# A graph network and a graph ODE on eight cores: a wide spread of c_n, X0's split moved, and a new order of work in the second product

## The chip, the cores and the metric

One Trainium2 chip, all eight of its cores. Each core runs the same program on its own share; the time is that of the slowest core, in microseconds on the device. A core has TensorE (PE; its weight loads are PEld), VectorE (DVE), ScalarE (ACT), GpSimd (POOL) and SyncE (SP), which issues most DMAs. They run their own queues in order and meet through semaphores.

## The reference

x is (16, 512, 128): 16 batches, 512 nodes, 128 features. adj is (512, 512). All in float32.

```python
# graph network
A_norm = A + eye;  deg = A_norm.sum(0) + A_norm.sum(1) - diag(A_norm)
A_hat = A_norm * dinv[:, None] * dinv[None, :]          # dinv = rsqrt(deg)
h = relu(batchnorm(einsum('nm,bmd->bnd', A_hat, x).reshape(-1, d) @ W1.T + b1))
gnn = batchnorm(h @ W2.T + b2)                           # over all batches and nodes
x = layernorm(x + gnn)
# graph ODE: 8 Euler steps with dt = 1/8
h = x @ fc_in_w.T + fc_in_b;  w_eff = w * clip(d, 0, 1) @ w.T
h = h + dt * (sigmoid(alpha) * 0.5 * (adj @ h - h) + h @ w_eff - h + x)   # 8 times
out = layernorm(x + h)
```

## The kernel before

Batch norm runs over all batches, so every core computes the graph network for all 16 batches, and the ODE for its own two. The eight Euler steps are one polynomial: with P the matrix of one step over the nodes and R that over the features, the result is a sum of powers of P times x times a matrix G_j, and the kernel makes P, its square P2 and the G_j once.

Products are made in float32r passes: a float32 operand is split into a high part, `..._hi`, and the rest, `..._lo`, and `split_mm` (L993) adds three passes, hi·hi, hi·lo and lo·hi. Some products are left as plain float32 matmuls, which appear as two records each. Nodes are four tiles of 128 (T = 4), the hidden layer two halves of 128 (FH = 2), f = 0 and 1.

The stages, with core 0's times:

- Start, to 17.8 us. SP loads vectors, the four row tiles of adj transposed (`A_T`), x[0] and, once adj has landed, the rest. TensorE runs a few idle products on a tile of zeros (`wake_clock`, L1023). The vector c_n (0.0625 times the sigmoid of alpha) is split and spread to a row over all partitions by eight 128-column passes (`spread`, L1016 and L1017), later scaled into `c_row`. VectorE adds two tiles to `A_sum` (L703), TensorE transposes it and tiles 2 and 3 (L1100), VectorE reduces the row sums (L708) to `deg` (L714), ScalarE the column sums; then dinv, `Ah_hi` and `Ah_lo` (L721, L726). X0's high and low part (L718, L723) are VectorE's, between these. GpSimd adds the identity to the diagonal blocks of `A_T` (L366). TensorE then makes batch 0's aggregate (`aggregate_first`) and spreads dinv over `bank[5]`.
- Aggregation, to 85 us: for each batch, 12 passes for A_hat times x and 2 x 3 for W1, with the making of P, P2's operands and G on ScalarE, VectorE and GpSimd alongside.
- Batch norm 1, to 89 us, with part of the square P2 on TensorE.
- Projection, 89 to 115 us: h @ W2, in eight pairs of batches, `project(j)`, j = 0..7, tiles e = 0 and 1 of a pair. ScalarE applies relu in place to `zT` (L574), both tiles and one half f at a time for the middle pairs, and writes `h_hi` of the second tile's half 1 (`h_high`, L578). VectorE writes `h_hi` and `h_lo` of the second tile's half 0 (L842, L845) and `h_lo` of half 1 (L847), and takes the batch-norm statistics of each finished tile from its bank (`o_stats`, L823). In a middle pair the first tile is two plain float32 products (L1164), the second six split passes; in pairs 0 and 7 both tiles are one plain product (L1173) and three passes. A pair writes the two banks of the pair two before it, so TensorE waits for their statistics: `pe.wait_ge(o_read, 2 * (j - 1))` at the head of `project(j)`. The order of each engine's queue is written out by hand.
- Batch norm 2 and the rest of the square, then the first layer norm, 118 to 127 us: y is transposed back (L1188), VectorE adds x (L876), takes statistics, writes x1 (`x_normalize`, L900) and its low part (L907); GpSimd writes the low parts of P2 (L427), which wait for P2's store, the third also for `x_scaled`.
- The ODE's products, to 167 us, nearly all TensorE, and the second layer norm with the stores: ScalarE normalizes tiles 0 to 2 (L654), VectorE the last (L980); SP stores three tiles and one half, ScalarE's queue the other half.

Of the kernel before, what the change touches and what calls it, by code (L numbers as in the profile page):

```python
# [24 lines left out]
P = 128  # L25
# [20 lines left out]
def gnn_core(nc, x, adj_t, adj, vectors, weights, out):  # L46
# [12 lines left out]
    with ExitStack() as ctx:  # L59
# [110 lines left out]
        center = at("center", 85.5, [P, P], F32R)  # L170
        g_tmp = at("g_tmp", 87.5, [P, 2, STEPS, D])
# [20 lines left out]
        def sem(name):  # L192
# [18 lines left out]
            "al_ready", "c_ready", "c_row_mm", "c_row_ready"))  # L211
        Pn_scaled, PT_scaled, c_d_ready, eye_scaled = (sem(n) for n in (
# [30 lines left out]
        y_mom, y_sd, y_norm, out_act, out_dve = (sem(n) for n in ("y_mom", "y_sd", "y_norm", "out_act", "out_dve"))  # L243
# [48 lines left out]
        def relu_count(j, f, to):  # L292

            before = 0 if j == 0 else 2 * j + 2
            return before + f + 1 + (FH * (to - 1) if j in (0, PAIRS - 1) else 0)


        SPLIT_PAIRS = range(1, PAIRS - 1)

# [39 lines left out]
        def _(pool):  # L339
# [18 lines left out]
            for t in range(T):  # L358
# [36 lines left out]
            for b in range(B - 2):  # L395
# [17 lines left out]
                for m in G_ADDS.get(b, ()):  # L413
                    if m == 0:
# [6 lines left out]
            pool.tensor_scalar(W2_32[:], w2_raw, 1.0, 1.0, ALU.mult, ALU.mult).then_inc(W2_32_ready, 1)  # L421
            pool.tensor_tensor(h_lo[(PAIRS - 1) % SLOTS][:, 1], zT[:, 0, B - 1],
                               h_hi[(PAIRS - 1) % SLOTS][:, 1].bitcast(F32), ALU.subtract).wait_op(
                                   h_hi0, PAIRS + 2, GE).then_inc(h_lo0_last, 1)
# [7 lines left out]
            pool.wait_ge(x_scaled, 1)  # L432
# [4 lines left out]
        def _(act):  # L437
# [144 lines left out]
            for b in range(2):  # L582
                for f in range(FH):
                    relu(0, f, b, b + 1)
            for j in range(1, PAIRS):
                if j == PAIRS - 1:
                    act.wait_ge(z_stored, FH * B)
                    for b in range(2):
                        for f in range(FH):
                            relu(j, f, b, b + 1)  # L590
                    break
                for f in range(FH):
                    relu(j, f, 0, 2)
# [6 lines left out]
                if j in SPLIT_PAIRS:  # L600
                    h_high(j)
# [56 lines left out]
            for t in range(T):  # L658
                act.activation(rs_y[:, 0, t], mv_y[:, t, :, 1], ACT.Sqrt, bias=eps).wait_op(
                    y_mom, t + 1, GE).then_inc(y_sd, 1)  # L660
                if t:

                    for b in range(OWN):
# [6 lines left out]
        def _(dve):  # L670
            links = [0]

            def linked(instruction):
# [14 lines left out]
                dve_link, n, GE).then_inc(c_ready, 1)  # L688

# [21 lines left out]
            for part in range(3):  # L711
# [5 lines left out]
            dve.wait_ge(*x_arrived(0))  # L717
            dve.tensor_copy(X_hi[:, 0], x_tile(0)).then_inc(X0_hi_ready, 1)  # L718
# [4 lines left out]
            dve.tensor_tensor(X_lo[:, 0], x_tile(0), X_hi[:, 0].bitcast(F32), ALU.subtract).wait_op(  # L723
                X0_hi_ready, 1, GE).then_inc(X0_split, 1)
            for t in range(T):
# [3 lines left out]
            n = linked(dve.tensor_copy(dinv_hi, dinv).wait_op(dinv_ready, 1, GE))  # L729
# [101 lines left out]
            for j in range(1, PAIRS):  # L831
# [520 lines left out]
```

## Time and profile before

| | us |
|---|---|
| median of 3 runs | 173.09 (172.95 to 173.1) |
| the profiled execution | 173.5 |
| its span, slowest core (core 0) | 172.0 |
| fastest core (core 5) | 170.3 |
| TensorE busy | 162.2 (94%) |
| VectorE busy | 115.1 (67%) |
| ScalarE busy | 105.7 (61%) |
| GpSimd busy | 64.3 (37%) |
| chain that ended last: TensorE, VectorE, DMA, ScalarE | 80%, 12%, 3%, 2% |

The profile is one execution, and its times are from the span's first instruction. Busy shares are means over stages with different limits. A matmul's record lasts longer than its place in the queue, since matmuls are pipelined: 512 columns have a record of 0.39 us and follow each other every 0.23. In the same way VectorE's and ScalarE's records overlap by about 0.1 us. "Idle before" in brackets names what ended the wait.

### The profile page before, as it was taken

Reading aid. Unit: us, or ns where it says so; the run is one execution under the profiler, and the core shown is the slowest. Engines: PE = TensorE matmul, PEld = TensorE weight load, DVE = VectorE, ACT = ScalarE, POOL = GpSimd, SP = SyncE. Lnnn points to the kernel's source line nnn. Section 1 sums busy time; section 2 is a strip of 40 time slices with the busy share of each in tenths; the row PEclk is TensorE's granted clock in tenths of the full one; section 3 lists DMA queues with packets and bytes.
Section 4 is the critical chain, followed back from the end, with each engine's and each line's share of the span. In section 5 each row is a group of like instructions: output and inputs, shape, how many; then the busy total and the mean of one; then the engine's idle time right before and its main releaser. Section 6 shows DMA issues by size and latency. Waiting matters only on the chain.

```text
span 172.0 us, 2458 instructions; the slowest of 8 cores (170.3 to 172.0 us)
## 1 busy us (share of the span) xinstructions
PE 162.2 (94%) x804; PEld 131.2 (76%) x804; DVE 115.1 (67%) x244; ACT 105.7 (61%) x227; POOL 64.3 (37%) x68
## 2 busy tenths in 40 slices
PE   4999999999999999999999999999989999999980
PEld 3876788788888888888666655668669889999980
DVE  2379889799777787668966999958994123211263
ACT  5538459989968888766489999907842123201142
POOL 6150229988888888795500000143410000000000
PEclk9999999999999999999999999999999999999999
DMA  6669522222124100000000000000000000000003
GB/s 101 218 155 306 168 67 63 61 61 61 61 65 136 49 0 2 0 4 0 0 0 0 0 0 0 6 0 0 0 0 0 4 0 0 0 4 0 0 11 111
DMA packets 4043, 7.36 MB, mean 43 GB/s; under 512 B 448, under 2 KB 1216, under 8 KB 3904
## 3 DMA queue, kind: packets, MB, share of 16 engines
q1 hardware_dynamic: 3888, 7.15, 15.2%
q8 instruction: 6, 0.10, 0.2%
q10 hardware_dynamic: 144, 0.07, 0.1%
q14 instruction: 5, 0.04, 0.1%
HBM read 6.69 MB, written 0.52 MB: 42 GB/s over the span
## 4 chain that ended last, share of the span: by engine, by line
PE 80%; DVE 12%; DMA 3%; ACT 2%; issue 1%; SPq 0%; DVEq 0%; ACTq 0%
PE banks L993 66%; PE banks L1164 6%; DMA A_T<-adj_t 3%; PE banks L1173 2%; PE banks L1100 2%; DVE Ah_lo L726 2%; DVE x L900 1%; DVE x_lo L907 1%; PE banks L1067 1%; DVE st_y L971 1%; DVE st_x L882 1%; ACT zT L574 1%; DVE small L807 1%; PE banks L1209 1%; PE banks L1211 1%
## 5 line engine op out<-in xcount | busy, mean ns | idle before, releaser
L993 PE MATMUL banks<-Ah_hi,X_hi 128*128 128x512 f32 x60 | 23.6, 394 | 0.0
L993 PE MATMUL banks<-Ah_lo,X_hi 128*128 128x512 f32 x60 | 23.4, 390 | 0.0
L993 PE MATMUL banks<-Ah_hi,X_lo 128*128 128x512 f32 x60 | 23.4, 390 | 0.0
L574 ACT ACTIVATE zT<-zT,small 128x1024 f32<-128x1024 f32 (+1 forms) x20 | 19.9, 1056 | 0.4 <-DVE small L817 0.4
L369 POOL TENSOR_TENSOR X_lo<-X_ring,X_hi 128x512 fp32r<-128x512 f32 x12 | 16.0, 1335 | 10.4 <-ACT X_hi L446 10.4
L766 DVE TENSOR_TENSOR ag_lo<-ag,ag_hi 128x512 fp32r<-128x512 f32 x15 | 17.3, 1153 | 3.7 <-ACT ag_hi L480 2.6
L770 DVE BATCH_NORM_STATS2 st<-zT 128x6 f32<-128x512 f32 x28 | 19.0, 681 | 0.0
L487 ACT ACTIVATE zT<-banks 128x512 f32<-128x512 f32 x32 | 17.4, 588 | 2.5 <-DVE st L780 2.4
L480 ACT ACTIVATE ag_hi<-ag 128x512 fp32r<-128x512 f32 x15 | 9.5, 633 | 12.6 <-DVE ag L762 12.6
L762 DVE TENSOR_TENSOR ag<-banks,dinv_row 128x512 f32<-128x512 f32 x16 | 11.0, 688 | 8.9 <-PE banks L993 8.9
L949 DVE TENSOR_TENSOR V_lo<-banks,V_hi 128x256 fp32r<-128x256 f32 x12 | 4.7, 423 | 15.6 <-ACT V_hi L647 15.6
L647 ACT ACTIVATE V_hi<-banks 128x256 fp32r<-128x256 f32 x12 | 4.4, 383 | 16.1 <-PE banks L993 16.1
L993 PE MATMUL banks<-V_hi,P_hi 128*128 128x256 f32 x48 | 13.6, 283 | 0.0
L993 PE MATMUL banks<-V_hi,P_lo 128*128 128x256 f32 x48 | 13.6, 283 | 0.0
L993 PE MATMUL banks<-V_lo,P_hi 128*128 128x256 f32 x48 | 13.6, 283 | 0.0
L993 PEld LDWEIGHTS banks<-Ah_hi,X_hi 128*128 128x128 f32 x60 | 11.3, 188 | 2.6 <-POOL X_lo L369 0.2
L993 PEld LDWEIGHTS banks<-Ah_lo,X_hi 128*128 128x128 f32 x60 | 11.3, 188 | 2.4
L993 PEld LDWEIGHTS banks<-Ah_hi,X_lo 128*128 128x128 f32 x60 | 11.3, 188 | 2.1
L391 POOL TENSOR_TENSOR G<-G,g_tmp 128x384 f32<-128x384 f32 (+3 forms) x15 | 12.7, 869 | 0.3
L823 DVE BATCH_NORM_STATS2 st<-banks 128x6 f32<-128x512 f32 x16 | 11.1, 693 | 1.7 <-PE banks L993 1.7
L993 PE MATMUL banks<-ag_lo,W_hi 128*128 128x512 f32 x30 | 11.8, 393 | 0.0
L993 PE MATMUL banks<-ag_hi,W_hi 128*128 128x512 f32 x30 | 11.8, 393 | 0.0
(222 smaller groups left out, 432.8 us busy)
## 6 DMA issues: line engine op xcount, KB each, us to landing
X_ring<-x SPq DMA_DIRECT2D x14, 256.0 KB, 2.9
A_T<-adj_t SPq DMA_DIRECT2D x4, 256.0 KB, 5.6
A_n<-adj SPq DMA_DIRECT2D x1, 1024.0 KB, 8.9
X_own<-x SPq DMA_DIRECT2D x2, 256.0 KB, 4.1
out<-y_out SPq DMA_DIRECT2D x3, 128.0 KB, 1.8
raw<-weights SPq DMA_DIRECT2D x1, 320.0 KB, 4.7
vec<-vectors SPq DMA_DIRECT2D x1, 73.5 KB, 2.0
out<-y_out ACTq DMA_DIRECT2D x1, 64.0 KB, 1.8
```

The source lines that it names most:

```text
L369: pool.tensor_tensor(X_lo[:, b % 2], x_tile(b), X_hi[:, b % 2].bitcast(F32), ALU.subtract).wait_op(X_hi_ready, b, GE).then_inc(X_split, 1)
L391: added = pool.tensor_tensor(G_32[:, slots], G_32[:, slots], g_tmp[:, m % 2, slots], ALU.add)
L480: act.activation(ag_hi[:, b % 2], ag_32[:, b % 2], ACT.Copy).wait_op(ag32_ready, b + 1, GE).then_inc(ag_hi_ready, 1)
L487: act.activation(zT[:, f, b], z_bank(b, f), ACT.Copy).wait_op(z_done, FH * b + f + 1, GE).then_inc(z_stored, 1)
L574: act.activation(z, z, ACT.Relu, bias=t1[:, f:f + 1], scale=s1[:, f:f + 1]).then_inc(h_ready, 1)
L762: dve.tensor_tensor(ag_32[:, b % 2], bank[b % 2], dinv_row[:], ALU.mult).wait_op(agg_done, b + 1, GE).then_inc(ag32_ready, 1)
L766: dve.tensor_tensor(ag_lo[:, b % 2], ag_32[:, b % 2], ag_hi[:, b % 2].bitcast(F32), ALU.subtract).wait_op(ag_hi_ready, b + 1, GE).then_inc ...
L770: return dve.bn_stats(st1[:, f, b], zT[:, f, b]).wait_op(z_stored, FH * b + f + 1, GE)
L823: dve.bn_stats(st2[:, 2 * j + e], o_bank(j, e)).wait_op(o_done, 2 * j + e + 1, GE).then_inc(o_read, 1)
L949: dve.tensor_tensor(V_lo[:, i % 2, t], v_cols(i, t).rearrange("p (b d) -> p b d", d=D), V_hi[:, i % 2, t].bitcast(F32), ALU.subtract).wait_op(
L993: done = pe.matmul(dst, w, m, start=begin, stop=end, skip_group_check=shared)
L1164: last = pe.matmul(o_bank(j, e), W2_32[:, f], zT[:, f, 2 * j], start=f == 0, stop=f == FH - 1).wait_op(h_ready, relu_count(j, f, 2), GE)
```

## The change

It does the following.

- c_n: two VectorE products write identity times c_n's high and low part into a wide tile `c_eye`, and two 512-column passes with `ones` replace the eight passes of `spread`. One more wake pass stands behind `r_power(1)`.
- X0: its high part goes to ScalarE, behind the column sums, its low part to GpSimd, ahead of the last addition of the diagonal. dinv's split moves between the first `Ah_lo` tiles, and its spread into `aggregate_first`, before the products of tile 3.
- Projection: in the middle pairs ScalarE's relu takes half 1 first, then `h_high`, then half 0; pair 0 takes half 1 first too. Pairs 2, 4 and 6 (`THREE_SPLIT`) split half 0 of their first tile as well, which VectorE does; the last pair's second tile splits half 1. `h_lo` of half 1 goes from VectorE to GpSimd, behind the pair's last subtraction on VectorE. VectorE's queue for a pair is now all copies, all subtractions, then both statistics.
- The third P2 low part waits for x1's split instead of `x_scaled`; VectorE's moments of the second batch follow both x1 low parts; `p2_times_x(0)` waits for each P2 part by itself.
- Tail: VectorE normalizes one tile of T - 2, and ScalarE one less.

```diff
@@ relu order, and which tiles split half 0
+            if j == 0:
+                return FH - f + FH * (to - 1)
+            if j < PAIRS - 1:
+                return before + FH - f
+            return before + f + 1 + FH * (to - 1)
+        THREE_SPLIT = (2, 4, 6)
+        def f0_tiles(j):
+            return (0, 1) if j in (0, PAIRS - 1) or j in THREE_SPLIT else (1,)
...
@@ gpsimd
+                if t == T - 1:
+                    pool.tensor_tensor(X_lo[:, 0], x_tile(0), X_hi[:, 0].bitcast(F32), ALU.subtract).wait_op(
+                        X0_hi_ready, 1, GE).then_inc(X0_split, 1)
                 pool.tensor_tensor(diag, diag, ident[:], ALU.add).then_inc(eye_added, 1)
...
+            for j in SPLIT_PAIRS:
+                pool.wait_ge(h_lo0, f0_count(j, 1))
+                pool.tensor_tensor(h_lo[j % SLOTS][:, 2], zT[:, 1, 2 * j + 1], h_hi[j % SLOTS][:, 2].bitcast(F32),
+                                   ALU.subtract).wait_op(h_hi1, j, GE).then_inc(h_lo1, 1)
...
             p2_low(1)
-            pool.wait_ge(x_scaled, 1)
+            pool.wait_ge(x1_split[0], 2)
             p2_low(2)
@@ scalar
+            act.activation(X_hi[:, 0], x_tile(0), ACT.Copy).wait_op(*x_arrived(0), GE).then_inc(X0_hi_ready, 1)
             act.activation(sd, deg, ACT.Sqrt).wait_op(deg_ready, 1, GE).then_inc(sd_ready, 1)
...
-                for f in range(FH):
-                    relu(j, f, 0, 2)
+                relu(j, 1, 0, 2)
...
-                if j in SPLIT_PAIRS:
-                    h_high(j)
+                h_high(j)
+                relu(j, 0, 0, 2)
...
+                    if t == T - 1:
+                        act.wait_ge(out_half, 1)
+                    for b in range(OWN - (t == T - 1)):
@@ vector
+            c_diagonal(0, c_n_hi)
+            c_diagonal(1, c_n_lo)
...
-            dve.wait_ge(*x_arrived(0))
-            dve.tensor_copy(X_hi[:, 0], x_tile(0)).then_inc(X0_hi_ready, 1)
...
-            dve.tensor_tensor(X_lo[:, 0], x_tile(0), X_hi[:, 0].bitcast(F32), ALU.subtract).wait_op(
-                X0_hi_ready, 1, GE).then_inc(X0_split, 1)
...
+            ah_low(0)
+            n = linked(dve.tensor_copy(dinv_hi, dinv))
+            ah_low(1)
             dve.tensor_tensor(dinv_lo, dinv, dinv_hi.bitcast(F32), ALU.subtract).wait_op(
                 dve_link, n, GE).then_inc(dinv_ready, 1)
+            for t in range(2, T):
+                ah_low(t)
...
-                dve.tensor_copy(hi[:, 1], z[:, 1]).wait_op(h_ready, relu_count(j, 0, 2), GE).then_inc(h_hi0, 1)
+                for e in f0_tiles(j):
+                    dve.tensor_copy(hi[:, e], z[:, e]).wait_op(h_ready, relu_count(j, 0, 2), GE).then_inc(h_hi0, 1)
+                for e in f0_tiles(j):
+                    dve.tensor_tensor(lo[:, e], z[:, e], hi[:, e].bitcast(F32), ALU.subtract).wait_op(
+                        h_hi0, f0_count(j, e), GE).then_inc(h_lo0, 1)
                 if j >= 2:
                     o_stats(j - 2, 1)
-                dve.tensor_tensor(lo[:, 1], z[:, 1], hi[:, 1].bitcast(F32), ALU.subtract).wait_op(
-                    h_hi0, j + 2, GE).then_inc(h_lo0, 1)
-                dve.tensor_tensor(h_lo[j % SLOTS][:, 2], zT[:, 1, 2 * j + 1], h_hi[j % SLOTS][:, 2].bitcast(F32),
-                                  ALU.subtract).wait_op(h_hi1, j - SPLIT_PAIRS[0] + 1, GE).then_inc(h_lo1, 1)
                 o_stats(j - 1, 0)
...
             x1_low(0, 0)
-            n = x_moments(1, range(0, 1))
             x1_low(0, 1)
-            n += x_moments(1, range(1, T))
+            n = x_moments(1, range(T))
...
+            dve.tensor_scalar(y_out[:, T - 2, 1], y_cols(T - 2, 1), mv_y[:, T - 2, 1, 0:1], rs_y[:, 1, T - 2, 1:2],
+                              ALU.subtract, ALU.mult).wait_op(y_norm, T - 1, GE).then_inc(out_half, 1)
@@ tensor
+                pe.wait_ge(dinv_ready, 2)
+                spread(bank[5], dinv_hi, dinv_lo, range(T)).then_inc(dinv_row_mm, 1)
                 product(3, True, X_hi, Ah_hi, Ah_hi_ready, 3)
...
-            spread(bank[3], c_n_hi, c_n_lo, range(T)).then_inc(c_row_mm, 1)
+            for part in range(2):
+                last = pe.matmul(bank[3], ones[:], c_eye[:, part].rearrange("p t n -> p (t n)"), start=part == 0,
+                                 stop=part == 1).wait_op(c_eye_ready, part + 1, GE)
+            last.then_inc(c_row_mm, 1)
             r_power(1)
+            wake_clock(1)
...
-                    if j in SPLIT_PAIRS and e == 0:
+                    if e not in f0_tiles(j):
...
+                    if b == 0:
+                        pe.wait_ge(P2_ready, t + 1)
...
-            pe.wait_ge(P2_ready, T)
             p2_times_x(0)
```

## Rows read from the trace of the kernel before

**Rows 1.** All cores: span and mean granted clock of TensorE.

```profile
core 0: 172.0 us, clock 0.999
...
core 5: 170.3 us, clock 1.000
```

**Rows 2.** Timeline, TensorE, cores 0 and 5: start, us, line, tiles, count, idle.

```profile
8.35 1.08 PE L1100 MATMUL banks<-ident,A_sum 128*128 128x128 f32 x4 [0.22 <-DVE A_sum L703]
...
7.70 0.63 PE L1100 MATMUL banks<-ident,A_sum 128*128 128x128 f32 x4
```

**Rows 3.** Chain of waits of core 0: start, us, what ended last.

```profile
96.19 1.72 PE banks L1164 x4
97.90 1.38 PE banks L993 x6
...
121.17 2.04 DVE x L900 x4
...
124.08 1.40 DVE x_lo L907
```

**Rows 4.** Timeline of VectorE, core 5, start.

```profile
10.96 0.48 DVE L721 TENSOR_SCALAR Ah_hi<-A_T,small 128x512 fp32r<-128x512 f32 x1
11.36 0.68 DVE L723 TENSOR_TENSOR X_lo<-X_ring,X_hi 128x512 fp32r<-128x512 f32 x1
11.96 2.73 DVE L726 SCALAR_TENSOR_TENSOR Ah_lo<-A_T,small,Ah_hi 128x512 fp32r<-128x512 f32 x4
```

**Rows 5.** Timeline of GpSimd, core 5, start: the four diagonal additions.

```profile
8.73 1.70 POOL L366 TENSOR_TENSOR A_T<-A_T,ident 128x128 f32<-128x128 f32 x4
```

**Rows 6.** Timeline of ScalarE, core 0, first pairs of the projection.

```profile
87.46 5.20 ACT L574 ACTIVATE zT<-zT,small 128x512 f32<-128x512 f32 x6 [0.40 <-DVE small L817]
92.69 0.63 ACT L578 ACTIVATE h_hi<-zT 128x512 fp32r<-128x512 f32 x1
93.22 2.36 ACT L574 ACTIVATE zT<-zT,small 128x1024 f32<-128x1024 f32 x2
```

**Rows 7.** Timeline of VectorE, core 0, pair 2 of the projection.

```profile
94.57 0.41 DVE L842 CAST h_hi<-zT 128x512 fp32r<-128x512 f32 x1
94.89 0.69 DVE L823 BATCH_NORM_STATS2 st<-banks 128x6 f32<-128x512 f32 x1
95.50 0.67 DVE L845 TENSOR_TENSOR h_lo<-zT,h_hi 128x512 fp32r<-128x512 f32 x1
```

**Rows 8.** Timeline of VectorE, core 0, first layer norm.

```profile
123.47 0.41 DVE L907 TENSOR_TENSOR x_lo<-x,x_hi 128x256 fp32r<-128x256 f32 x1
...
127.65 1.11 DVE L900 TENSOR_SCALAR x<-xy,small,rs_x 128x128 f32<-128x128 f32 x4
```

**Rows 9.** Timeline of GpSimd, core 0, first layer norm.

```profile
121.32 1.30 POOL L427 TENSOR_TENSOR P_lo<-P,P_hi 128x512 fp32r<-128x512 f32 x1 [1.02 <-DVE rs_x L894]
123.90 1.29 POOL L427 TENSOR_TENSOR P_lo<-P,P_hi 128x512 fp32r<-128x512 f32 x1 [1.28 <-ACT P L530]
```

**Rows 10.** Timeline of TensorE, core 0, first layer norm.

```profile
123.36 0.63 PE L1203 MATMUL banks<-ident,x 128*128 128x128 f32 x4 [0.40 <-DVE x L900]
...
126.80 0.36 PE L993 MATMUL banks<-G_hi,x1T_hi 128*128 128x256 f32 x1 [0.54 <-DVE x1T_lo L911]
```

**Rows 11.** Timeline of ScalarE, core 0, first layer norm.

```profile
124.03 0.60 ACT L622 ACTIVATE x1T_hi<-banks 128x512 fp32r<-128x512 f32 x1 [0.21 <-PE banks L1203]
```

**Rows 12.** Timeline of all engines, core 0, tail.

```profile
168.48 0.79 ACT L654 ACTIVATE y_out<-banks,rs_y 128x128 f32<-128x128 f32 x2
...
169.76 0.39 SPq L335 DMA_DIRECT2D out<-y_out  x1
```

**Rows 13.** Stretches, cores 1 and 3: sum, busy of each engine, PEclk, DMA, GB/s.

```profile
166.78:169.10 2.32, 0.00 (x0) 0.00 (x0) 1.79 (x9) 1.75 (x6) 0.00 (x0) 1.00 0.33 113
169.30:171.60 2.30, 0.00 (x0) 0.00 (x0) 0.00 (x0) 0.00 (x0) 0.00 (x0) 0.50 0.36 114
...
165.66:170.40 4.74, 0.00 (x0) 0.00 (x0) 1.84 (x9) 1.75 (x6) 0.00 (x0) 1.00 0.34 111
```

More of the change, by code:

```diff
@@ L242, in gnn_core @@
         V_mm, V_hi_ready, V_split = sem("V_mm"), sem("V_hi_ready"), sem("V_split")
[L243 removed]
+        y_mom, y_sd, y_norm, out_act, out_dve, out_half = (sem(n) for n in (
+            "y_mom", "y_sd", "y_norm", "out_act", "out_dve", "out_half"))
         block = ctx.enter_context(nc.Block())
@@ L294, in relu_count, with f0_count @@
             before = 0 if j == 0 else 2 * j + 2
-            return before + f + 1 + (FH * (to - 1) if j in (0, PAIRS - 1) else 0)
-        SPLIT_PAIRS = range(1, PAIRS - 1)
+            if j == 0:
[3 more added lines that the diff above has]
+            return before + f + 1 + FH * (to - 1)
+        SPLIT_PAIRS = range(1, PAIRS - 1)
+        THREE_SPLIT = (2, 4, 6)
+        def f0_tiles(j):
+            return (0, 1) if j in (0, PAIRS - 1) or j in THREE_SPLIT else (1,)
+        def f0_count(j, e):
+            return sum(len(f0_tiles(i)) for i in range(j)) + f0_tiles(j).index(e) + 1
         F_FROM, PN_FROM, PT_FROM = 4, 4, 5
@@ L582, in _ @@
             for b in range(2):
-                for f in range(FH):
+                for f in reversed(range(FH)):
                     relu(0, f, b, b + 1)
@@ L590, in _ @@
                             relu(j, f, b, b + 1)
+                    act.wait_ge(o_done, 2 * (j - SLOTS + 1))
+                    h_high(j)
                     break
-                for f in range(FH):
-                    relu(j, f, 0, 2)
+                relu(j, 1, 0, 2)
                 if j == SLOTS - 1:
@@ L688, in _, with c_diagonal @@
                 dve_link, n, GE).then_inc(c_ready, 1)
+            def c_diagonal(part, values):
+                dve.tensor_tensor(c_eye[:, part], ident[:].rearrange("p (t n) -> p t n", t=1).broadcast_to([P, T, P]),
+                                  values.bitcast(F32).rearrange("p (t n) -> p t n", n=1).broadcast_to([P, T, P]),
+                                  ALU.mult).wait_op(c_ready, 1, GE).then_inc(c_eye_ready, 1)
+            c_diagonal(0, c_n_hi)
+            c_diagonal(1, c_n_lo)
             def r_powers(k):
@@ L722, in _, with ah_low @@
                 dinv_ready, 1, GE).then_inc(Ah0_hi_ready, 1)
-            dve.tensor_tensor(X_lo[:, 0], x_tile(0), X_hi[:, 0].bitcast(F32), ALU.subtract).wait_op(
-                X0_hi_ready, 1, GE).then_inc(X0_split, 1)
-            for t in range(T):
+            def ah_low(t):
                 dve.scalar_tensor_tensor(out=Ah_lo[:, t], in0=A_T[:, t], scalar=dinv[:, t:t + 1],
@@ L857, in _ @@
                 o_stats(PAIRS - 2, e)
+            dve.tensor_tensor(h_lo[(PAIRS - 1) % SLOTS][:, 2], zT[:, 1, B - 1],
+                              h_hi[(PAIRS - 1) % SLOTS][:, 2].bitcast(F32), ALU.subtract).wait_op(
+                                  h_hi1, PAIRS - 1, GE).then_inc(h_lo1, 1)
             for e in range(2):
@@ L1120, in _ @@
             aggregate_first()
-            pe.wait_ge(dinv_ready, 2)
-            spread(bank[5], dinv_hi, dinv_lo, range(T)).then_inc(dinv_row_mm, 1)
             for b in range(1, B):
@@ L1157, in project @@
                     singly = j in (0, PAIRS - 1)
-                    n0 = j + 2 if not singly else (0 if j == 0 else PAIRS) + e + 1
-                    lo0 = (h_lo0_last, 1) if j == PAIRS - 1 and e else (h_lo0, n0)
+                    lo0 = None
+                    if e in f0_tiles(j):
+                        n0 = f0_count(j, e)
+                        lo0 = (h_lo0_last, 1) if j == PAIRS - 1 and e else (h_lo0, n0)
                     first_half = (o_bank(j, e), W2_hi[:, 0], W2_lo[:, 0], h_hi[j % SLOTS][:, e], h_lo[j % SLOTS][:, e])
-                    if j in SPLIT_PAIRS and e == 0:
-                        for f in range(FH):
-                            last = pe.matmul(o_bank(j, e), W2_32[:, f], zT[:, f, 2 * j], start=f == 0,
-                                             stop=f == FH - 1).wait_op(h_ready, relu_count(j, f, 2), GE)
-                    elif j in SPLIT_PAIRS:
+                    if e not in f0_tiles(j):
+                        for f in reversed(range(FH)):
+                            last = pe.matmul(o_bank(j, e), W2_32[:, f], zT[:, f, 2 * j], start=f == FH - 1,
+                                             stop=f == 0).wait_op(h_ready, relu_count(j, f, 2), GE)
+                    elif e and j:
                         n1 = j - SPLIT_PAIRS[0] + 1
```

10 lines of the change are left out of this document (5 added, 5 removed).

## The prediction

> **What bounds the kernel now.** I read the table of all cores first, since the time is that of the slowest [rows 1]: core 0 with 172.0 us, core 5 the fastest with 170.3; of the eight, three lie near the first and five near the last. The start splits them [rows 2]: core 0's first transpose starts 0.65 us later (its DMA), and the same four transposes then take 1.08 us there and 0.63 on core 5. The reader should see the two levels of TensorE's clock, 1.2 and 2.4 GHz. Of the 1.7 us between the cores about 1.0 is left for the cold transposes. Then I read the chain of waits [rows 3]. From 17.8 us on it is nearly all TensorE; the places where another engine ends last are the start, the batch-norm turns, the first layer norm (VectorE's x at 121.17, x_lo at 124.08) and the tail. So an edit pays only where TensorE waits, or where it takes passes off TensorE; and a new wait in the projection stage (89 to 114 us), where TensorE has none, costs its full length.
>
> **The change part by part.** All times are of the profiled execution: 173.5 us for a span of 172.0, 1.5 us around it. The median of the runs shown is 173.09, 0.4 lower; I carry the change over to that.
>
> *Start.* The eight 128-column passes of c_n become two of 512, fed by two VectorE products in a stretch where VectorE waits for TensorE and then for a DMA. TensorE afterwards waits for A_sum anyway (0.22 us idle on core 0 [rows 2]), so the passes themselves are worth nothing; were that cover gone, the extra wake pass would cost one cold pass, twice the 0.23 us that six warm ones in 1.38 give [rows 3], 0.46. What they may do is keep TensorE denser, so that fewer cores enter the transposes cold. Bounds: 0 and the whole 1.0 of the slow cores; I take -0.5, halfway, since no row shows which it is nearer.
>
> Moving X0 takes 0.60 us (0.68 with its overlap [rows 4]) out of VectorE ahead of the four Ah_lo. But GpSimd now makes X_lo, in 1.29 us (the same form and size [rows 9]), between the third and the fourth addition of its diagonal: on core 5 three of the four additions from 8.73 end near 10.0 [rows 5], a little earlier if r_low(1) comes earlier, so X_lo would hold 9.8 to 11.1, and the fourth addition another 0.45. VectorE's Ah_hi is due at 10.96 [rows 4]. What happens when such operations meet, the trace shows: the second x_lo of the layer norm takes 1.40 us on the chain [rows 3], where its sister took 0.41 [rows 8], and ends just after GpSimd's P_lo, 123.90 + 1.29 [rows 9]. So Ah_hi waits until about 11.1 and Ah_lo until GpSimd's addition is done, 11.1 + 0.40 + 0.45 = 11.95, against 11.96 before [rows 4]. Gain 0. TensorE's dinv passes, moved forward, gain nothing while VectorE brings ag_32 no earlier. Bounds: -0.6 without a collision, +0.3 if the tiny reciprocal waits too; I take 0, since the row nearest in kind is the blocked x_lo. The Trainium skill (SBUF — State Buffer, "SBUF: two separate sides") says that VectorE with two SBUF inputs and GpSimd hold one port pair by turns, each for a whole instruction; the x_lo row agrees, and by that rule the move gives 0, without it -0.6. SP's wait for X_lo ahead of the load of x[4] is met at 11.1 instead of 12.04 (11.36 + 0.68 [rows 4]), so SP loses nothing.
>
> *Projection.* Products: pairs 2, 4 and 6 exchange one plain fp32 product for three split passes. A pair now takes 1.72 (two fp32 products, four records) + 1.38 (six passes) [rows 3]; one fp32 product is 0.86, three passes 0.69, so 0.17 less per pair, and 0.17 for the last tile: 4 x 0.17 = -0.7. ScalarE's work per pair is the same, VectorE's falls.
>
> The order is what costs. ScalarE's relu now runs the second half first, then the copy h_hi, then the first half. From [rows 6]: four short relus are (5.20 - 2.36) / 4 = 0.71 apart, a long one 1.13 (ending 1.23 after its start), a copy 0.54 (0.63). So: short relus 87.46 to 90.30; pair 1: second half, copy (from 91.55), first half 92.09 to 93.31; pair 2: second half from 93.22, copy from 94.48, first half 95.02 to 96.24. Before, this relu ended at 93.22 + 1.23 = 94.45. VectorE's queue for pair 2 begins with a wait for just this relu, and its statistics of the first pair's second tile, o_stats(0,1), have moved behind the copies and subtractions of pair 2: two copies 0.33 apart and two subtractions 0.61 apart [rows 7] take 96.27 to 98.15, the statistics 0.69 more: 98.84. TensorE may begin pair 2 only when these have been read (o_read: pair 2 writes the banks of pair 0). Before, they ran from 94.89 to 95.58 [rows 7] and TensorE began pair 2 at 96.19 on the chain, without a wait [rows 3]. Now it is done with pair 1 at about 96.3 (GpSimd's h_lo, 94.5 + 1.29, holds its last pass by 0.2) and stands until 98.9: 2.6 us idle where there was none, a start 2.8 to 2.9 us later. Queued behind that wait are all products that follow; TensorE has no other work there. Afterwards the same test passes: the statistics for pair 4 end at 104.7, TensorE comes at 104.9; ScalarE and VectorE run ahead of it, but nothing is caught up, since TensorE itself is the bound. Stage: +2.9 - 0.7 = +2.2, bounds +1.8 and +2.5, from the 0.2 us by which each end of the idle time may move.
>
> *Layer norm.* GpSimd's P2 low parts 2 and 3 now wait for x1_split. They ran in the middle of VectorE's x and x_lo [rows 9]: four x took 2.04 on the chain [rows 3], 1.11 without GpSimd [rows 8]; x_lo 1.40 against 0.41. VectorE wins 1.9 us, TensorE not all of it. Its transposes start at 122.8, when its own passes end, instead of 123.36 behind 0.40 idle [rows 10]; four transposes (0.44) and eight passes of 0.23 bring it to 125.1. ScalarE's x1T_hi has 0.21 idle ahead of it [rows 11], so it can end 0.2 earlier, at 124.4, and VectorE's x1T_lo 0.67 later, at 125.1. The next passes start near 125.2 instead of 126.80 [rows 10]: -1.6. Bounds -0.9 (the two idle times of rows 10 alone, 0.40 + 0.54) and -1.7. The moved low parts now run 123.3 to 125.9; the first is wanted twelve 256-column and six 512-column passes after 125.2, 12 x 0.115 + 6 x 0.23 = 2.8 us. Were GpSimd 2 us later, TensorE would wait for them.
>
> *Tail.* ScalarE normalizes one tile less, of two in 0.79 us, ahead of the third store [rows 12], VectorE does it while ScalarE takes the root, and SP issues the last store 0.2 us earlier than 169.76 [rows 12]. -0.2; bounds -0.35 and 0, since ScalarE's own last store does not move.
>
> *Clock in the new gap.* 2.6 us without a matmul have no like in mid-kernel before. At the end two cores lie about it [rows 13]: core 1's granted clock is 1.00 for 2.32 us after its last matmul and 0.50 from there on, core 3's still 1.00 after 4.74. So it may fall to 1.2 GHz on some cores and not on others. Fallen, each pass costs double. Bounds 0 and +2: core 0 runs at half rate from its first passes to after 9 us [rows 2], and each 4 us at half rate lose 2. For a core that falls I take +1.5, as part of the low stretch may lie in the gap itself. The Trainium skill (TensorE: Matmul & The Clock Gate, "HAM oscillation — how this bites in real kernels") says that waits between bursts of matmuls send the array back to its low clock; core 1 agrees, core 3 does not within its span.
>
> The sum. Every core: 0 + 2.2 - 1.6 - 0.2 = +0.4. Without a fall the slowest core is 172.0 + 0.4 - 0.5 = 171.9. With falls on some, a core that started warm comes to 170.3 + 0.4 + 1.5 = 172.2, with core 0's late DMA to 172.9, one that started cold to 173.9; I take 173.0, that is +1.0.
>
> **The rivals.** (1) The gap without a fall of the clock: 171.9 in the profile, -0.1, so 173.0. For it: core 3 [rows 13]. Against: there are eight cores and the slowest counts. (2) On the other side, the shared port at the start: if Ah_hi and Ah_lo do not wait for GpSimd, VectorE's 0.6 us reach TensorE's first W1 products in full, 171.9 - 0.6 = 171.3, so 172.4. It decides where GpSimd's X_lo ends before Ah_hi is due, 10.96 on core 5 [rows 4]. Against: the blocked x_lo; and it shows only if the clock holds. (3) The gap does not arise, because the wait on o_read is met in time, and the change does what it says: -0.7 - 0.2 (pair 0 starts earlier) - 1.6 - 0.2 - 0.5 = -3.2, so 169.9. Against: the order of three queues, which leaves no other path; o_stats(0,1) would have to run 2.6 us ahead of its place.
>
> **How the numbers follow.** Gap with a fallen clock: 0.60, 173.1 + 1.0 = 174.1, own range 173.3 to 175.3. Gap, clock holds: 0.22, 172.5 to 173.5. Port rival: 0.10, about 172.4. No gap: 0.08, about 169.9. About 0.2% (0.35 us) is what a measurement of this kernel can tell from no change. Slower: 0.95 of the first and a fifth of the second, 0.61. Same: the rest of the first, half of the second, some of the third, 0.16. Faster: 0.23. The range leaves out the last case and the ends of the others: 172.3 to 175.3.
>
> **What would show it.** Right: in TensorE's timeline an idle time of over 2 us near 96 to 99, ended by VectorE's statistics of the projection; pairs of 2.9 and 3.1 us behind it; VectorE's four x in 1.1 us and next to no idle TensorE ahead of the passes behind them; a granted clock of 0.5 on some cores behind the gap. Wrong: no idle time before pair 2; Ah_lo 0.6 us earlier against A_sum; three cold starts of eight as before; P2 low parts that hold TensorE.

## The result, and the profile after

The changed kernel takes 174.23 us (median of 11 runs, lowest 174.04) against 173.10 for the kernel before: a ratio of 1.0077, 95% interval 1.0049 to 1.0106. It is slower by 1.1 us, where 1.0 was forecast. Two of the 11 runs took about 191 us, with cores of one die at a granted clock down to 0.83; without them the median is 174.16, and the differences from 174.23 below would be 0.07 smaller. Its profiled execution took 174.6 us for a span of 173.1.

The table of all cores of the changed kernel (span, mean granted clock), which answers to [rows 1]:

```profile
core 0: 172.1 us, clock 0.984
...
core 2: 170.6 us, clock 0.999
core 3: 173.1 us, clock 0.974
...
core 6: 170.4 us, clock 1.000
```

Before, two groups of cores were told apart by their start. Now the first four transposes take 0.60 to 0.74 us on all eight cores, none the 1.08 of [rows 2], and the groups are cores 2 and 6 with a full clock, five cores at 0.984 to 0.990 whose spans are about 1.5 us longer, and core 3 at 0.974. The page's slices say when (the granted clock in tenths, 40 slices of 4.3 us, core 3): in the kernel before the clock's row is 9 throughout.

```profile
PE   4979999999999999999997699999999999999990
...
PEclk9999999999999999999999569999999999999997
```

The hole in TensorE's row and the low clock right behind it lie at 91 to 104 us. The chain of waits of core 6, which kept its clock, shows what made the hole (start, us, what ended last):

```profile
92.76 1.24 ACT zT L598
94.00 0.02 issue
94.02 0.76 DVE h_hi L881 x2
94.78 0.07 DVE h_lo L883
94.86 0.45 issue
95.30 0.68 DVE h_lo L883
95.99 0.62 DVE st L861
96.61 0.14 issue
96.74 1.10 PE banks L1221 x2
```

In [rows 3] the chain ran through TensorE alone here. Now it leaves it for ScalarE's relu of half 0, VectorE's two copies, two subtractions and the statistics. TensorE's timeline on the same core says the same from its side:

```profile
93.74 0.51 PE L1035 MATMUL banks<-h_lo,W_hi 128*128 128x512 f32 x1 [0.17 <-POOL h_lo L443]
96.74 1.10 PE L1221 MATMUL banks<-zT,W 128*128 128x512 f32 x2 [2.50 <-DVE st L861]
```

That is 2.50 us idle, ended by the statistics of the projection, and 0.17 by GpSimd's h_lo just ahead. Reckoned from the first relu, pair 2 starts at 96.74 - 85.20 = 11.54 us; in the kernel before at 96.03 - 87.46 = 8.57 (the relu of [rows 6]). It is 2.97 later.

Three cores in the same stretches (length, each engine's busy time as PE, PEld, DVE, ACT, POOL, then the granted clock, the DMA share and GB/s): first core 0, then core 3, then core 6, each from just after the gap.

```profile
96.80:99.70 2.90, 2.77 (x8) 1.93 (x9) 2.87 (x5) 2.87 (x4) 1.75 (x2) 0.76 0.00 0
99.90:102.90 3.00, 3.00 (x9) 1.84 (x8) 2.57 (x5) 2.54 (x4) 0.87 (x2) 0.70 0.00 0
...
96.80:99.70 2.90, 2.90 (x5) 1.67 (x6) 2.10 (x4) 2.87 (x5) 1.75 (x2) 0.50 0.00 0
99.90:102.90 3.00, 3.00 (x8) 2.20 (x7) 2.87 (x6) 1.25 (x2) 0.17 (x1) 0.54 0.00 0
...
96.80:99.70 2.90, 2.90 (x11) 2.08 (x12) 2.78 (x5) 2.87 (x4) 1.75 (x2) 1.00 0.00 0
```

On core 3 TensorE works at 1.2 GHz right behind the gap, on core 0 it falls a little later, on core 6 it stays at 2.4 GHz. The last pass of the projection starts 29.34 us after the first relu on core 6, 30.90 on core 0 and 32.17 on core 3: the fall costs 1.6 us on a core like core 0 and 2.8 on core 3.

The layer norm is where the change gains. Timeline of core 0, the engines VectorE, TensorE and GpSimd in turn (start, us, line, operation), which answers to [rows 8 to 10]:

```profile
122.98 1.11 DVE L941 TENSOR_SCALAR x<-xy,small,rs_x 128x128 f32<-128x128 f32 x4
124.34 0.87 DVE L948 TENSOR_TENSOR x_lo<-x,x_hi 128x256 fp32r<-128x256 f32 x2
...
124.69 0.60 PE L1251 MATMUL banks<-ident,x 128*128 128x128 f32 x4
127.07 0.36 PE L1035 MATMUL banks<-G_hi,x1T_hi 128*128 128x256 f32 x1
...
125.36 2.54 POOL L450 TENSOR_TENSOR P_lo<-P,P_hi 128x512 fp32r<-128x512 f32 x2 [3.18 <-DVE x_lo L948]
```

The four x take 1.11 us and both x_lo together 0.87; neither product of TensorE has idle time ahead of it any more. From the transposes of y to the second batch's transposes the stage takes 14.80 us, 16.42 before, on all eight cores within 0.02: -1.62.

### The profile page after: what moved, and what is told of

The parts are those of the page before. It is cut to its first block, busy times and chain, and to the rows that moved or that the text cites. A ratio compares the mean times of both kernels' runs of the same rounds, so it can differ in the third digit from the quotient of the medians.

```text
span 173.1 us, 2475 instructions; the slowest of 8 cores (170.4 to 173.1 us)
## 1 busy us (share of the span) xinstructions
PE 162.0 (94%) x803; PEld 131.1 (76%) x803; DVE 115.0 (66%) x246; ACT 106.8 (62%) x228; POOL 73.6 (43%) x75
## 4 chain that ended last, share of the span: by engine, by line
PE 80%; DVE 10%; ACT 5%; issue 2%; POOL 1%; DVEq 0%; POOLq 0%; ACTq 0%
PE banks L1035 67%; ACT zT L598 4%; PE banks L1221 3%; PE banks L1212 2%; PE banks L1065 2%; DVE Ah_lo L760 2%; PE banks L1257 1%; PE banks L1259 1%; PE banks L1263 1%; PE banks L1112 1%; DVE st_y L1011 1%; DVE small L745 1%; PE banks L1236 1%; DVE small L845 1%; ACT rs_y L684 1%
## 5 line engine op out<-in xcount | busy, mean ns | idle before, releaser
L443 POOL TENSOR_TENSOR h_lo<-zT,h_hi 128x512 fp32r<-128x512 f32 x6 | 7.7, 1284 | 22.1 <-DVE h_lo L883 22.1
L1035 PE MATMUL banks<-h_hi,W_hi 128*128 128x512 f32 x20 | 12.3, 614 | 0.0
```

Source lines behind the costliest of these rows:

```text
L443: pool.tensor_tensor(h_lo[j % SLOTS][:, 2], zT[:, 1, 2 * j + 1], h_hi[j % SLOTS][:, 2].bitcast(F32), ALU.subtract).wait_op(h_hi1, j, GE).t ...
L1035: done = pe.matmul(dst, w, m, start=begin, stop=end, skip_group_check=shared)
```

## The experiments

Times are medians beside runs of the kernel before on the same chip (173.13 to 173.24); ratios stand with their 95% interval. The theory was the prediction's: VectorE's statistics, put behind copies that wait for a late relu, open the gap, and the gap lets the clock fall.

**The projection put back as before**, all else as changed. The edit in short:

```diff
-                relu(j, 1, 0, 2)
+                for f in range(FH):
+                    relu(j, f, 0, 2)
...
-                for e in f0_tiles(j):
-                    dve.tensor_copy(hi[:, e], z[:, e]).wait_op(h_ready, relu_count(j, 0, 2), GE).then_inc(h_hi0, 1)
-                for e in f0_tiles(j):
-                    dve.tensor_tensor(lo[:, e], z[:, e], hi[:, e].bitcast(F32), ALU.subtract).wait_op(
-                        h_hi0, f0_count(j, e), GE).then_inc(h_lo0, 1)
+                dve.tensor_copy(hi[:, 1], z[:, 1]).wait_op(h_ready, relu_count(j, 0, 2), GE).then_inc(h_hi0, 1)
                 if j >= 2:
                     o_stats(j - 2, 1)
+                dve.tensor_tensor(lo[:, 1], z[:, 1], hi[:, 1].bitcast(F32), ALU.subtract).wait_op(
+                    h_hi0, j + 2, GE).then_inc(h_lo0, 1)
+                dve.tensor_tensor(h_lo[j % SLOTS][:, 2], zT[:, 1, 2 * j + 1], h_hi[j % SLOTS][:, 2].bitcast(F32),
+                                  ALU.subtract).wait_op(h_hi1, j - SPLIT_PAIRS[0] + 1, GE).then_inc(h_lo1, 1)
                 o_stats(j - 1, 0)
```

> The changed kernel with the projection stage put back as before: order of relu, products, subtractions and statistics on all engines. Start, layer norm and tail stay changed. Theory (the projection holds the whole loss): its stage takes 24.8 us again, no clock falls, and the other parts keep their gains, about -0.4 at the start, -1.6 in the layer norm, -0.1 in the tail: 174.2 - 2.5 - 1.5 = 170.2, or 2.9 below the kernel before. Rival (the start's or the layer norm's edits only shift waits and part of the loss is theirs): above 171.5.

Measured: 170.26 us, ratio 0.9838 (0.9806 to 0.9870), 2.9 below the kernel before. The stage from the first relu to the last pass takes 26.95 us, as before (26.94). So the whole loss, and more, sits in the projection: 174.23 - 170.26 = 3.97 us.

**The gap filled with idle products**, which keeps the late start of pair 2 and takes away TensorE's idleness alone:

```diff
+                if j == 2:
+                    for _ in range(10):
+                        pe.matmul(bank[2], Pn_hi[:, 0, 0:P], PT_hi[:, 0], start=True, stop=True)
                 if j >= 2:
                     pe.wait_ge(o_read, 2 * (j - 1))
```

> The changed kernel with ten idle products of 512 columns (10 x 0.23 = 2.3 us) into an unused bank ahead of pair 2's wait on o_read, so that TensorE works through the gap without gaining anything. Theory (the idle time lets the clock fall): pair 2 starts at the same place, 9.5 us after the stage's start, no granted clock of 0.5 follows, and the time is 174.2 - 1.5 = 172.7, the spans of all cores within 0.6 us of 170.6. Rival (the clock falls for another reason, such as the denser stages before it): still 0.5 on several cores near 96 us, and 174.2. Second rival (the fall costs nothing on the chain): clock full, time unchanged.

Measured: 172.79 us, ratio 0.9977 (0.9965 to 0.9988). Core 0 in the gap and in pair 2 behind it:

```profile
93.90:96.90 3.00, 2.79 (x11) 1.99 (x11) 2.67 (x6) 2.97 (x4) 0.56 (x2) 1.00 0.00 0
96.96:99.98 3.02, 3.02 (x12) 2.15 (x12) 2.85 (x5) 2.99 (x5) 1.87 (x2) 1.00 0.00 0
```

TensorE is busy where it stood, the granted clock stays at 1.00 behind it, and no core of the eight shows 0.5 between its start and its last products; their spans lie between 170.5 and 171.0. The stage takes 29.34 us, to the hundredth what it takes on core 6 of the changed kernel. So the 3.97 us split in two: 174.23 - 172.79 = 1.44 is the fallen clock, shown by useless work that makes the kernel faster, and 172.79 - 170.26 = 2.53 the late start.

**Statistics first**: in the changed kernel, VectorE's queue alone is mended.

```diff
+                if j >= 2:
+                    o_stats(j - 2, 1)
                 for e in f0_tiles(j):
                     dve.tensor_copy(hi[:, e], z[:, e]).wait_op(h_ready, relu_count(j, 0, 2), GE).then_inc(h_hi0, 1)
...
-                if j >= 2:
-                    o_stats(j - 2, 1)
                 o_stats(j - 1, 0)
```

> The changed kernel, but VectorE takes the statistics of pair j-2's second tile ahead of the copies and subtractions of pair j. Theory (order): in the changed kernel these statistics stand behind copies that wait for the late relu of half 0, so TensorE starts pair 2 3.05 us later than before (9.50 against 6.45 us after the stage's start) and six of eight cores then run 3.4 us or more at half clock, about 1.5 us of loss. With the statistics first the wait on o_read is met; what is late next is h_lo of pair 2's first tile (about 0.45 us) and GpSimd's h_lo (about 0.6 us). The stage then takes 25.3 us instead of 27.3, no clock falls, and the time is 174.2 - 2.0 - 1.5 = 170.7. Rival (GpSimd): its 1.29 us per h_lo sets the pace, the place of the statistics is worth under 0.5, and the time stays at 173.7 or above.

Measured: 171.22 us, ratio 0.9883 (0.9864 to 0.9901): -3.0 against the changed kernel instead of -3.5. No clock falls. Of the wait on o_read ahead of pair 2 nothing is left; what is late next is GpSimd, as its timeline and TensorE's show on core 1:

```profile
96.46 1.28 POOL L443 TENSOR_TENSOR h_lo<-zT,h_hi 128x512 fp32r<-128x512 f32 x1 [2.44 <-DVE h_lo L885]
...
97.80 0.50 PE L1035 MATMUL banks<-h_lo,W_hi 128*128 128x512 f32 x1 [0.38 <-POOL h_lo L443]
```

GpSimd can start only after VectorE's second subtraction and then takes 1.28 us; TensorE's last pass of pair 2 waits for it. The stage takes 27.98 us on core 0. The rival is refuted as the main cause, but not wholly wrong: with the late relu GpSimd's h_lo does hold passes.

**Relu of half 0 first again**, with VectorE's new order left in place:

```diff
             if j < PAIRS - 1:
-                return before + FH - f
+                return before + f + 1
...
-                relu(j, 1, 0, 2)
+                for f in range(FH):
+                    relu(j, f, 0, 2)
...
                 h_high(j)
-                relu(j, 0, 0, 2)
```

> The changed kernel, but ScalarE's relu of the middle pairs takes half 0 first again, and the high part of half 1 follows both halves. VectorE's new order stays. Theory (late relu plus statistics behind the subtractions): half 0 of pair 2 is ready 1.8 us earlier, so the statistics end 1.8 us earlier and pair 2 starts 7.7 us after the stage's start (9.5 in the changed kernel, 6.45 before), with about 1.2 us idle. If the clock holds over that, 174.2 - 1.8 - 1.5 = 170.9; if it falls, 172.4. Rival (the relu order does not matter, the statistics would be late anyway): 9.5 as before and 174.2.

Measured: 170.81 us, ratio 0.9884 (0.9835 to 0.9932). TensorE on core 1, and the clock in the gap and behind it:

```profile
95.20 1.10 PE L1221 MATMUL banks<-zT,W 128*128 128x512 f32 x2 [1.17 <-DVE st L861]
...
93.90:95.10 1.20, 0.13 (x1) 0.00 (x0) 1.20 (x3) 1.20 (x2) 0.51 (x1) 1.00 0.00 0
95.20:98.20 3.00, 3.00 (x11) 2.15 (x12) 2.84 (x5) 2.97 (x5) 1.65 (x2) 1.00 0.00 0
```

The gap is 1.17 us, as expected 1.2, still ended by the statistics, and over it the clock holds on all eight cores. So both edits of the order are needed for the whole gap, and each alone still delays the stage.

**Both orders mended**, which keeps every other part of the change:

> The changed kernel with both orders mended: statistics of pair j-2 ahead of the copies and relu of the middle pairs with half 0 first. Three split tiles, h_lo of half 1 on GpSimd, start, layer norm and tail stay as changed. Theory (only the order cost; the three-pass tiles are worth 0.16 a pair): no idle time in the projection, its stage takes 24.8 - 0.6 = 24.2 us, and the time is that of the projection as before less 0.6: 169.7. Rival (GpSimd's h_lo at 1.29 us each, or VectorE's four extra operations, hold passes of TensorE): stage 24.8 or more, 170.3 or above.

Measured: 169.73 us, ratio 0.9806 (0.9781 to 0.9831), 3.5 below the kernel before: the fastest of all. TensorE's first product of pair 2 on core 0 follows without idle time, and GpSimd's h_lo ends (94.48 + 1.30 = 95.78) before its pass at 96.47:

```profile
93.53 0.39 PE L1035 MATMUL banks<-h_lo,W_hi 128*128 128x512 f32 x1
93.76 1.02 PE L1221 MATMUL banks<-zT,W 128*128 128x512 f32 x2
...
96.47 0.39 PE L1035 MATMUL banks<-h_lo,W_hi 128*128 128x512 f32 x1
...
94.48 1.30 POOL L443 TENSOR_TENSOR h_lo<-zT,h_hi 128x512 fp32r<-128x512 f32 x1 [1.96 <-DVE h_lo L885]
```

Now the stage can be set out from all runs, from the first relu to the start of the last pass, on a core whose clock held:

| kernel | us | against both mended |
|---|---|---|
| before (core 0) | 26.94 | +0.69 |
| both orders mended (core 0) | 26.25 | 0 |
| half 0 first, statistics behind (core 0) | 27.59 | +1.34 |
| statistics first, relu of half 0 late (core 0) | 27.98 | +1.73 |
| changed (core 6) | 29.34 | +3.09 |

The two orders cost 1.34 and 1.73 alone and 3.09 together: the sums agree, but the places do not. With the statistics behind, and in the changed kernel, nearly all is lost ahead of pair 2, which starts 1.32 (core 1) and 3.07 us (core 6) later than with both mended. With the relu late, it starts 0.42 later on core 1; 1.20 are lost by the end of pair 2, and about 0.5 in the last pair, where TensorE waits for the statistics once more. That the costs add is thus measured, but no mechanism is shown for it. The 0.69 is what the kernel before lacks against both mended in this stage, the four three-pass tiles above all, forecast at 0.7; h_lo on GpSimd, in the same difference, was not taken apart.

**The P2 low parts alone**, on the kernel before:

```diff
             p2_low(1)
-            pool.wait_ge(x_scaled, 1)
+            pool.wait_ge(x1_split[0], 2)
             p2_low(2)
```

> The kernel before with one line changed: GpSimd's third P2 low part waits for the split of x1 instead of x_scaled, nothing else. Theory (GpSimd's low parts block VectorE's x and x_lo): four x take 1.1 us instead of 2.04, x_lo 0.41 instead of 1.40, TensorE's idle times in the layer norm go, -1.6: 171.5. Rival (the order of the moments of the second batch is needed too): about -0.9, 172.2, with VectorE's moments between the two x_lo still ahead of x1T_lo. Second rival (P2's low parts come late and TensorE waits for them): no gain, 173.1.

Measured: 171.46 us, ratio 0.9891 (0.9873 to 0.9909). On core 1, VectorE and GpSimd:

```profile
119.74 1.11 DVE L900 TENSOR_SCALAR x<-xy,small,rs_x 128x128 f32<-128x128 f32 x4
...
121.10 0.42 DVE L907 TENSOR_TENSOR x_lo<-x,x_hi 128x256 fp32r<-128x256 f32 x1
121.64 0.41 DVE L907 TENSOR_TENSOR x_lo<-x,x_hi 128x256 fp32r<-128x256 f32 x1
122.19 2.54 POOL L427 TENSOR_TENSOR P_lo<-P,P_hi 128x512 fp32r<-128x512 f32 x2 [3.23 <-DVE x_lo L907]
```

One line is worth 1.8 us; the stage is 14.80 us, as in the changed kernel, so the new order of the moments adds nothing. The same four x that took 2.04 us and the x_lo that took 1.40 in [rows 3] take 1.11 and 0.41 once GpSimd's subtraction stands behind them. The low parts do not come late for TensorE.

**The start's first part alone**, c_n wide and the wake pass, on the kernel before:

```diff
+            c_diagonal(0, c_n_hi)
+            c_diagonal(1, c_n_lo)
...
-            spread(bank[3], c_n_hi, c_n_lo, range(T)).then_inc(c_row_mm, 1)
+            for part in range(2):
+                last = pe.matmul(bank[3], ones[:], c_eye[:, part].rearrange("p t n -> p (t n)"), start=part == 0,
+                                 stop=part == 1).wait_op(c_eye_ready, part + 1, GE)
+            last.then_inc(c_row_mm, 1)
             r_power(1)
+            wake_clock(1)
```

> The kernel before, with the first part of the start alone: c_n spread by two 512-column passes fed by two VectorE products, and one more wake pass ahead of the wait for A_sum. Theory (denser passes keep the clock): three of eight cores of the kernel before reach the transposes at half clock and come about 1.0 us later; with the wide passes none or few do, and since the slowest core counts, the time falls by up to 1.0: 172.1 to 172.6. Rival (the passes are worth nothing, TensorE waits for A_sum anyway, and the clock rises when it does): 173.1, with two to four cores cold as before.

Measured: 172.71 us, ratio 0.9977 (0.9960 to 0.9993), between the theory's 172.6 and the rival's 173.1. The first four transposes on cores 2 and 5 of this run:

```profile
8.16 0.63 PE L1111 MATMUL banks<-ident,A_sum 128*128 128x128 f32 x4 [0.64 <-DVE A_sum L714]
...
8.48 1.09 PE L1111 MATMUL banks<-ident,A_sum 128*128 128x128 f32 x4 [0.37 <-DVE A_sum L714]
```

Two of eight cores are still cold here, as the rival allows, so this run alone does not decide. I call a core cold where its twelve transposes end over 3.5 us after A_sum begins (2.34 at full clock). In the five profiles with the narrow spread (the kernel before and the runs of this section that change P2's wait, X0 or the tail alone) 18 of 40 cores are cold, in the seven with the wide one 3 of 56. On each of these 18 and 3 cores the first four transposes take 1.07 us or more, against 0.63. So the wide passes and the wake pass together do bring most cores to full clock; which of the two does it was not tested, and why two of the three remaining cores fell to this one run is open.

**The start's second part alone**, X0 and dinv moved, and then **the same with X0's low part back on VectorE**, that is without the three lines of GpSimd and with the two of VectorE's subtraction:

```diff
+                if t == T - 1:
+                    pool.tensor_tensor(X_lo[:, 0], x_tile(0), X_hi[:, 0].bitcast(F32), ALU.subtract).wait_op(
+                        X0_hi_ready, 1, GE).then_inc(X0_split, 1)
...
+            act.activation(X_hi[:, 0], x_tile(0), ACT.Copy).wait_op(*x_arrived(0), GE).then_inc(X0_hi_ready, 1)
...
-            dve.tensor_copy(X_hi[:, 0], x_tile(0)).then_inc(X0_hi_ready, 1)
...
-            dve.tensor_tensor(X_lo[:, 0], x_tile(0), X_hi[:, 0].bitcast(F32), ALU.subtract).wait_op(
-                X0_hi_ready, 1, GE).then_inc(X0_split, 1)
...
+            ah_low(0)
+            n = linked(dve.tensor_copy(dinv_hi, dinv))
+            ah_low(1)
...
```

The second text names the first of the two runs s2_x0_moved.

> The kernel before, with the second part of the start alone: X0's high part on ScalarE, its low part on GpSimd ahead of the last diagonal addition, dinv's split between the Ah_lo tiles, its spread inside the first aggregate. Theory (shared port): Ah_hi and Ah_lo of VectorE wait for GpSimd, so what VectorE is spared is given back and the time is 173.1 within 0.2. Rival (part of it reaches the path): in the changed kernel the first ag_lo stands 11.5 to 12.0 us after A_sum against 12.03 before and the projection 80.5 to 81.05 against 81.1, which would give up to -0.5: 172.6. Warm and cold cores in the same number as before either way.

> The kernel s2_x0_moved, but X0's low part stays on VectorE, ahead of the four Ah_lo as before; X0's high part on ScalarE and dinv's moves remain. Theory (GpSimd and VectorE take turns, so the moved low part gives VectorE only about 0.2 of its 0.6 us, and 0.26 of the gain comes from dinv's small operations leaving the place behind Ah_lo): warm cores have the first ag_lo 11.8 us after A_sum (before 12.03, s2_x0_moved 11.67 and 11.88), and the time is 172.85. Rival (no blocking: the low part's move is worth its full 0.6 us): ag_lo about 12.2 to 12.3 after A_sum and 173.3. Second rival (the low part's move is worth nothing): ag_lo as in s2_x0_moved and 172.8 at most.

Measured: 172.81 us, ratio 0.9975 (0.9964 to 0.9985), and 173.07, ratio 0.9991 (0.9981 to 1.0000). The first run refutes my gain of 0, the second says from where it comes. VectorE on core 5, with X0's low part on GpSimd (first two rows) and on VectorE (the other two); both cores are cold, their transposes end 3.62 and 3.63 us after A_sum, which begins at 7.21 and 7.49:

```profile
12.99 0.75 DVE L727 SCALAR_TENSOR_TENSOR Ah_lo<-A_T,small,Ah_hi 128x512 fp32r<-128x512 f32 x1
...
19.80 0.69 DVE L771 TENSOR_TENSOR ag_lo<-ag,ag_hi 128x512 fp32r<-128x512 f32 x1 [0.70 <-ACT ag_hi L484]
```

```profile
13.55 0.75 DVE L726 SCALAR_TENSOR_TENSOR Ah_lo<-A_T,small,Ah_hi 128x512 fp32r<-128x512 f32 x1
...
20.37 0.69 DVE L770 TENSOR_TENSOR ag_lo<-ag,ag_hi 128x512 fp32r<-128x512 f32 x1 [0.70 <-ACT ag_hi L481]
```

After A_sum the first Ah_lo starts at 5.78 with the low part on GpSimd and at 6.06 without; ag_lo at 12.59, 12.88, and 13.01 in the kernel before on a core as cold. So the moved low part brings 0.29 of its 0.60 us here, and dinv's small operations, off the path behind the four Ah_lo, another 0.13 (Ah_hi starts 5.06 to 5.07 after A_sum in all three, so X0's high part brings nothing). On the cores at full clock ag_lo stands 11.90 and 11.92 after A_sum in the second run, and 11.67 and 11.88 in the first: this is well short of the first rival's 12.2, but the moved low part brings 0.24 on one core and about 0.03 on the other. Against the second rival, that it brings nothing, speak the cold cores and the time, 173.07 where it allowed 172.8; the second run's own gain is at the edge of what can be told from none.

**The tail alone**, on the kernel before:

```diff
+                    if t == T - 1:
+                        act.wait_ge(out_half, 1)
-                    for b in range(OWN):
+                    for b in range(OWN - (t == T - 1)):
...
+            dve.tensor_scalar(y_out[:, T - 2, 1], y_cols(T - 2, 1), mv_y[:, T - 2, 1, 0:1], rs_y[:, 1, T - 2, 1:2],
+                              ALU.subtract, ALU.mult).wait_op(y_norm, T - 1, GE).then_inc(out_half, 1)
```

> The kernel before with the tail's edit alone: VectorE normalizes one tile of T - 2, ScalarE one less, ScalarE's store order unchanged. The prediction put this at -0.2, bounds -0.35 and 0, since SP's last store is issued earlier: 172.9. Rival (ScalarE's own last store, which does not move, ends last; in the changed kernel the second layer norm's first statistics to the end take 7.94 us on core 0 against 7.99 before): -0.05, 173.05, which is no measurable change.

Measured: 173.11 us, ratio 0.9996 (0.9988 to 1.0005): no change.

The parts add up. From the medians beside their own runs of before: low parts -1.78, c_n -0.53, X0 -0.43, tail -0.06, together -2.80; the run that has them all and the old projection gives -2.87. The +2.53 for the late start and +1.44 for the clock are by their making the rest up to the change (+1.10 beside these runs, +1.13 beside its own), so they test nothing further.

## Why the prediction was right, and where it was not

- **The gap.** Forecast 2.6 us idle ahead of pair 2, ended by the statistics, a start 2.8 to 2.9 us later: 2.50 idle and 2.97 later. The chain of waits names the same operations in the same order. The stage cost +2.40 against +2.2 forecast, within the bounds of +1.8 and +2.5 (+2.53 in time). The three-pass tiles gave their 0.69 only where nothing waits; in the changed kernel 0.57 of it is left (2.97 - 2.40).
- **The clock.** Forecast that it falls on some cores and not on others, +1.5 for a core that falls. It fell on six of eight; the run with the filled gap puts it at 1.44. The size was a choice between bounds of 0 and +2, and core 3 lost 2.8, beyond them. The cause is shown, not argued: TensorE's idleness alone was taken away. The Trainium skill (TensorE: Matmul & The Clock Gate, "HAM oscillation — how this bites in real kernels") describes this cycle of waits and low clock; cores 0 and 3 agree with it now, cores 2 and 6 went through the same 2.5 us without a fall.
- **The layer norm.** Forecast -1.6, measured -1.62 in the trace and -1.78 in time. The distance from the transposes to the next passes was worked out as 2.4 us; it is 127.07 - 124.69 = 2.38.
- **The start was the step that failed.** "Gain 0" for X0's and dinv's moves should have been -0.43. I let Ah_hi and Ah_lo wait for GpSimd's X_lo and its last addition one after the other, Ah_lo at 11.95 on core 5. VectorE (first two rows) and GpSimd of core 5 in the changed kernel, where X_lo lies as forecast, at 9.8 to 11.1, and behind them VectorE and GpSimd of core 0:

```profile
11.01 0.73 DVE L756 TENSOR_SCALAR Ah_hi<-A_T,small 128x512 fp32r<-128x512 f32 x1
11.78 0.75 DVE L760 SCALAR_TENSOR_TENSOR Ah_lo<-A_T,small,Ah_hi 128x512 fp32r<-128x512 f32 x1
...
9.78 1.27 POOL L383 TENSOR_TENSOR X_lo<-X_ring,X_hi 128x512 fp32r<-128x512 f32 x1
11.01 0.45 POOL L385 TENSOR_TENSOR A_T<-A_T,ident 128x128 f32<-128x128 f32 x1
...
11.02 0.49 DVE L756 TENSOR_SCALAR Ah_hi<-A_T,small 128x512 fp32r<-128x512 f32 x1
11.54 0.83 DVE L760 SCALAR_TENSOR_TENSOR Ah_lo<-A_T,small,Ah_hi 128x512 fp32r<-128x512 f32 x1
...
11.12 0.70 POOL L385 TENSOR_TENSOR A_T<-A_T,ident 128x128 f32<-128x128 f32 x1
```

  On core 5 Ah_hi takes 0.73 instead of 0.48 [rows 4], so it waits for GpSimd's addition, but then Ah_lo follows at once, at 11.78. After A_sum that is 4.86 (11.78 - 6.92) against 5.10 before. On core 0, where Ah_hi goes ahead of the addition as forecast, it is GpSimd's addition that takes 0.70 instead of 0.45; Ah_lo starts 4.62 after A_sum and loses 0.08 (0.83 instead of 0.75), not the 0.45 that I let it wait. So 0.24 to 0.40 of the 0.60 us came through on these two cores. The Trainium skill (SBUF — State Buffer, "SBUF: two separate sides") gives the port to whoever starts first, for a whole instruction; core 5's rows agree with that, and there my error was in the order of the turns. On core 0 the order was as forecast, and why Ah_lo waits so little is open. I also left out what moving dinv's two small operations saves VectorE behind Ah_lo, 0.13. The clock's share of the start came out at -0.53 (the interval of its ratio is -0.1 to -0.7) against -0.5: I had taken half of 0 to -1.0 for want of a row, so that it fits is luck.
- **The tail** was mis-sized: -0.06 instead of -0.2. I had named the reason as the upper bound. Counted from ScalarE's normalization of tile 0 (165.79 before, 166.04 in the changed kernel, core 0), SP's last store moves from 3.97 to 3.80 us, ScalarE's stays at 3.83: it is issued at 169.87 in the changed kernel, and is now the last.

```profile
169.84 0.39 SPq L351 DMA_DIRECT2D out<-y_out  x1
169.87 0.38 ACTq L695 DMA_DIRECT2D out<-y_out  x1
```

- **The total** of +1.0 met +1.13 partly because errors cancel: the start gave 0.43 more, the projection cost 0.2 to 0.3 more and the tail gave 0.14 less. The 173.0 itself was picked between 172.2 and 173.9, so that the total came within 0.13 us is in part luck. Of the rivals, the gap without a fall is the run with idle products (172.79, forecast 173.0), and the change without a gap is the run with both orders mended (169.73, forecast 169.9).

## What to carry to other kernels

When a queue is reordered by hand, follow the one operation in it that another engine's slot or bank waits for: here statistics of 0.69 us, moved behind four operations that wait for a later input, stopped the engine that bounds the kernel. An idle time on TensorE can be priced twice, once for its length and once for the clock: 2.50 us were here, on six cores of eight, 1.17 us were not. A gap that can't be closed can be worth filling with idle products (1.44 us here). It also matters beside which of VectorE's operations GpSimd works: its low parts stretched VectorE's x and x_lo, and beside the statistics and x1T_lo they cost next to nothing (x1T_lo 0.69 us with them, 0.67 in the kernel before). One changed wait was worth 1.8 us here, more than any other gain.

## What was not expected of the hardware

The same 2.50 us idle gave three outcomes in one execution: no fall on two cores, a fall that cost 1.6 us on a core like core 0, and one of 2.8 us on core 3 (32.17 - 29.34); 1.17 us idle gave none on eight cores. On core 0 the clock fell at 98.3 us, 1.4 us after pair 2 had started there, so the low stretch need not begin in the gap. And costs that I expected to overlap did not: two edits to the order of one stage cost 1.34 and 1.73 us apart and 3.09 together.
